# Graph attention on eight cores: a GpSimd power for the inverse root, fewer filler products, a new product order, later branches

**Profile.** One profiled execution on the slowest core, in us unless ns is written; L12 is line 12 of the kernel. 1 busy time (PEld: TensorE's weight loads), 2 busy tenths in 40 slices (PEclk: granted clock), 3 DMA queues, 4 the chain that ended last, 5 costly groups with the idle time before them and its releaser, 6 DMA issues.

```text
span 208.1 us, 4689 instructions; the slowest of 8 cores (205.9 to 208.1 us)
## 1 busy us (share of the span) xinstructions
PE 196.3 (94%) x1686; PEld 172.1 (83%) x1686; DVE 168.9 (81%) x562; ACT 157.5 (76%) x364; POOL 0.9 (0%) x9
## 2 busy tenths in 40 slices
PE   8099999999999999999999999999999999999990
PEld 8089988788888888888888888888888888888870
DVE  0478989999999999999999999999999663034451
ACT  2578899999989989998999899899989200044441
POOL 1000000000000000000000000000000000000000
PEclk9759999999999999999999999999999999999998
DMA  5999999999989977998798689675520000001111
GB/s 48 326 308 336 313 321 334 316 326 334 323 257 255 348 233 246 291 298 305 227 326 298 216 288 340 213 296 198 202 87 3 0 0 3 0 13 41 55 50 57
DMA packets 7658, 43.86 MB, mean 211 GB/s; under 512 B 848, under 2 KB 1872, under 8 KB 2640
## 3 DMA queue, kind: packets, MB, share of 16 engines
q1 hardware_dynamic: 7632, 43.52, 64.5%
HBM read 42.47 MB, written 1.05 MB: 209 GB/s over the span
## 4 chain that ended last, share of the span: by engine, by line
PE 77%; DMA 10%; ACT 6%; SPq 2%; DVE 1%; issue 1%; DVEq 0%
PE acc L949 24%; PE acc L946 24%; PE acc L947 24%; DMA arena<-adj_columns 10%; PE acc L981 4%; ACT arena L407 3%; ACT arena L439 1%; PE acc L972 1%; ACT arena L456 1%; SPq L348 1%; SPq L345 1%; DVE arena L691 1%; ACT act_out L419 0%; ACT act_out L425 0%; DVE dot_out L631 0%
## 5 line engine op out<-in xcount | busy, mean ns | idle before, releaser
L949 PE MATMUL acc<-arena 128*128 128x257 f16 x512 | 139.5, 275 | 0.0
L946 PE MATMUL acc<-arena 128*128 128x257 f16 x512 | 138.7, 272 | 0.6 <-DVE arena L691 0.6
L947 PE MATMUL acc<-arena 128*128 128x257 f16 x512 | 139.0, 272 | 0.0
L691 DVE SCALAR_TENSOR_TENSOR arena<-r_bc,u_word,arena 128x1024 f32<-128x1024 f32 (+1 forms) x65 | 82.1, 1263 | 5.0 <-PE acc L949 4.3
L407 ACT ACTIVATE arena<-arena 128x1024 bf16<-128x1024 int32 x64 | 66.6, 1042 | 1.1 <-DMA arena<-adj_columns 1.1
L946 PEld LDWEIGHTS acc<-arena 128*128 128x128 f16 x512 | 50.4, 98 | 7.6 <-DVE arena L691 1.4
L947 PEld LDWEIGHTS acc<-arena 128*128 128x128 f16 x512 | 49.6, 97 | 8.2
L949 PEld LDWEIGHTS acc<-arena 128*128 128x128 f16 x512 | 49.7, 97 | 6.5
L456 ACT ACTIVATE arena<-arena,value_scale 128x256 f16<-128x256 f32 x64 | 30.2, 494 | 0.0
L631 DVE SCALAR_TENSOR_TENSOR dot_out<-arena,wa_bc 128x256 bf16<-128x256 f32 x72 | 29.2, 416 | 1.1 <-ACT wa_bc L461 1.1
L679 DVE SCALAR_TENSOR_TENSOR arena<-arena,value_scale 128x256 f16<-128x256 f32 x64 | 29.6, 474 | 0.0
(11 more groups left out here) (64 smaller groups left out, 99.2 us busy)
## 6 DMA issues: line engine op xcount, KB each, us to landing
arena<-adj_columns SPq DMA_DIRECT2D x32, 1024.0 KB, 7.8
arena<-x_nodes SPq DMA_DIRECT2D x7, 1024.0 KB, 10.2
x_own<-x_nodes SPq DMA_DIRECT2D x4, 256.0 KB, 6.9
out_rows<-out_rows_sb SPq DMA_DIRECT2D x8, 128.0 KB, 1.8
score_sb<-w_columns_attn SPq DMA_DIRECT2D x1, 258.0 KB, 7.9
w_sb<-w_rows SPq DMA_DIRECT2D x1, 256.0 KB, 13.3
```

What stands on the lines that cost most here:

```text
L691: nc.vector.scalar_tensor_tensor(out=word[:, j % WORD_RING, rows], in0=r_bc[:, rows], scalar=u_word[:, j:j + 1], in1=mask[:, j % MASK_RING ...
L946: nc.tensor.matmul(sums, high, value_high, start=(j == 0), stop=False)
L947: last = nc.tensor.matmul(sums, rest, value_high, start=False, stop=False)
L949: last = nc.tensor.matmul(sums, high, value_rest, start=False, stop=(j == TILES - 1))
```

**Timings so far.**

| what | before |
|---|---|
| median of 3 runs | 209.05 us |
| the profiled execution: its own time | 209.9 us |
| its span on the slowest core (core 2), and on the eight cores | 208.1 us; 205.9 to 208.1 us |
| PE busy on core 2 | 196.3 us (94%) |
| DVE, ACT, POOL busy on core 2 | 168.9, 157.5, 0.9 us |
| granted TensorE clock, 5 to 10 and 10 to 15 us | 0.81 and 0.51 |
| granted TensorE clock, each stretch from 15 to 195 us | 1.00 |
| PE busy from 36 to 44 us: cores 2 and 6; cores 0, 1, 3, 4, 5 | 7.41 of 8 us; 8.00 of 8 us |
| store of a row block, issue to landing | 1.8 us |

**Computes.**

```
h   = relu(layernorm(x))                  # x: 8192 x 256, float32
h   = h @ W                               # W: 256 x 256
s1, s2 = h @ a1, h @ a2                   # attn = [a1; a2]
e   = leaky_relu(s1[:, None] + s2[None, :], 0.2)
e   = where(adj > 0, e, -9e15)            # adj: 8192 x 8192, int32
out = x + elu(softmax(e, axis=1) @ h)
```

**Change tried.** Four edits. The inverse root of a group's variances is now one GpSimd `pow` with -0.5, so DVE keeps 2 of the 13 small steps; those who used the 13th step wait for the power. The second filler goes from 22 to 14 products. The three products of a tile and row block go high by rest, high by high, rest by high. Every engine, not SyncE alone, waits for the last store before it branches.

```diff
-NORM_STEPS = 4 + 3 * NEWTON_STEPS
+NORM_STEPS = 2
-WARM_FIRST, WARM_SECOND, WARM_THIRD = 12, 22, 8
+WARM_FIRST, WARM_SECOND, WARM_THIRD = 12, 14, 8
...
         def in_general(eng, flag, hinted, general):
+            eng.wait_ge(out_stored, 16 * OWN)
             name = f"general_{eng.engine.value}"
...
                 sync.dma_start(out_dram[t], out_rows[:, t, :]).then_inc(out_stored, 16)
-            sync.wait_ge(out_stored, 16 * OWN)
...
+            pool.memset(neg_half[:, :], -0.5).then_inc(const_ready, 1)
+            pool.wait_ge(const_ready, 5)
...
+            for n in range(GROUPS):
+                pool.wait_ge(chain_step, chain_before(n) + NORM_STEPS)
+                pool.tensor_tensor(rstd[:, group_of(n)], var_eps[:, group_of(n)], neg_half[:, :], ALU.pow) \
+                    .then_inc(rstd_ready, 1)
...
-                elif i == 2:
-                    op = nc.vector.tensor_scalar(seed[:, g], var_eps[:, g].bitcast(I32), 1, None,
-                                                 ALU.logical_shift_right)
...
-                else:
-                    op = nc.vector.scalar_tensor_tensor(out=rstd[:, g], in0=newton[:, g], scalar=1.5,
-                                                        in1=rstd[:, g], op0=ALU.add, op1=ALU.mult)
...
             def finish_s2(p):
                 dve.wait_ge(s2_dotted, PARTS[p][1])
-                dve.wait_ge(chain_step, chain_normed(p))
+                dve.wait_ge(rstd_ready, max(p, 1))
...
             for k in range(GROUP):
                 dot_s1(k)
-                norm_step(0, next(steps))
             dve.wait_ge(s1_dotted, GROUP)
-            dve.wait_ge(chain_step, NORM_STEPS)
+            dve.wait_ge(rstd_ready, 1)
...
-                    if normed:
-                        norm_step(n, next(steps))
-                        if k == GROUP // 2:
-                            norm_step(n, next(steps))
+                    if more and k == GROUP // 2:
+                        norm_step(n, 0)
+                        norm_step(n, 1)
...
+                if "rest" in of:
+                    last = nc.tensor.matmul(sums, high, value_rest, start=False, stop=False)
                 if "high" in of:
                     nc.tensor.matmul(sums, high, value_high, start=(j == 0), stop=False)
-                    last = nc.tensor.matmul(sums, rest, value_high, start=False, stop=False)
-                if "rest" in of:
-                    last = nc.tensor.matmul(sums, high, value_rest, start=False, stop=(j == TILES - 1))
+                    last = nc.tensor.matmul(sums, rest, value_high, start=False, stop=(j == TILES - 1))
```

More of the change, by code:

```diff
@@ L46 @@
 LN_EPS = 1e-5
-RSQRT_SEED = float(0x5F3759DF)
-NEWTON_STEPS = 3
 MASKED = 9e15
@@ L100, in build_program @@
         ones = sb("ones", [PART, PART], FP32)
+        neg_half = sb("neg_half", [PART, GROUP], FP32)
         ln_weight = sb("ln_weight", [PART, 1], FP32)
@@ L114, in build_program @@
         var_eps = sb("var_eps", [PART, TILES], FP32)
-        seed = sb("seed", [PART, TILES], I32)
-        newton = sb("newton", [PART, TILES], FP32)
         rstd = sb("rstd", [PART, TILES], FP32)
@@ L210, in build_program @@
         chain_step = sem("chain_step")
+        rstd_ready = sem("rstd_ready")
         mean_ready = sem("mean_ready")
@@ L393, in _ @@
             pool.memset(ln_value[:, :], math.log(VALUE_SCALE)).then_inc(const_ready, 1)
-            pool.wait_ge(const_ready, 4)
+            pool.memset(neg_half[:, :], -0.5).then_inc(const_ready, 1)
+            pool.wait_ge(const_ready, 5)
             pool.affine_select(out=ident[:, :], in_=ident[:, :], compare_op=ALU.not_equal, fill=1.0, base=0,
                                pattern=[[-1, PART]], channel_multiplier=1).then_inc(const_ready, 1)
+            for n in range(GROUPS):
+                pool.wait_ge(chain_step, chain_before(n) + NORM_STEPS)
+                pool.tensor_tensor(rstd[:, group_of(n)], var_eps[:, group_of(n)], neg_half[:, :], ALU.pow) \
+                    .then_inc(rstd_ready, 1)
         @block.scalar
@@ L482, in _ @@
                 squares_by_act(1, k)
-            act.wait_ge(const_ready, 5)
+            act.wait_ge(const_ready, 6)
             act.wait_ge(s1_ready, 1)
@@ L707, in _ @@
             means(GROUP - 2, GROUP, FIRST_STEPS - 1)
-            steps = iter(range(NORM_STEPS))
-            for _ in range(NORM_STEPS - GROUP):
-                norm_step(0, next(steps))
+            for i in range(NORM_STEPS):
+                norm_step(0, i)
             for k in range(GROUP):
                 dot_s1(k)
-                norm_step(0, next(steps))
             dve.wait_ge(s1_dotted, GROUP)
-            dve.wait_ge(chain_step, NORM_STEPS)
+            dve.wait_ge(rstd_ready, 1)
             nc.vector.tensor_tensor(s1_own[:, :], raw_s1[:, :], rstd[:, 0:OWN], ALU.mult).then_inc(s1_ready, 1)
@@ L924, in _ @@
             keep_clock_up(WARM_SECOND)
-            pe.wait_ge(const_ready, 5)
+            pe.wait_ge(const_ready, 6)
             pe.wait_ge(r_word_ready, 2)
```

**Outcome.** Run time stayed within half a per cent, up by 0.31%.

| what | before | after |
|---|---|---|
| median | 209.18 us (8 runs, 209.03 to 209.48) | 209.77 us (8 runs, 209.46 to 210.15) |
| ratio to before, 95% interval | | 1.0031 [1.0019, 1.0044] |
| the profiled execution: time; spans of the cores | 209.9 us; 205.9 to 208.1 us | 209.46 us; 206.3 to 207.7 us |
| first product of the stream, median of the eight cores | 21.7 us | 20.4 us |
| last result written by DVE, slowest core shown | 204.12 + 0.43 = 204.55 us (core 2) | 201.18 + 0.42 = 201.60 us (core 0) |

The changed kernel is slower by 0.3%. The table already says where: its work ends 2.95 us sooner on the core that the page shows, and what follows the last result takes 2.5 us longer. All eight cores show the same two shifts, only with less gain in front (the last result came at 203.3 us before and 201.5 us after, as medians).

A forecast was written before the change was run, and what follows sets the result against it. On the slowest core TensorE waits for nobody from 41.7 us to the output tail, so its product stream passing that point sets the time. Gaining 0.4 to 1.0 less 0.1 against 209.05 gave 208.4 us, range 207.4 to 209.2.

The forecast's parts named there:

- At the end SP waited for the stores already; four more waits may cost 0.1 us.: End of the kernel: SyncE already waits for the last store, so waits on every engine may cost 0.1 us.
- The strongest way to a slower time: End: the other engines' branches, once hidden, stand behind the last store; at 1 us 209.6 us; slower had chance 0.14.
- The stream starts 1.6 to 1.9 us earlier.: Front: with a shorter filler and fewer DVE steps, TensorE's products, begun at 22.08 us, start 1.6 to 1.9 us earlier.
- the words of r: Front: the row factors' words, there at 18.46 us; DVE comes to them about 0.7 us sooner without small steps.
- Little of it reaches the end on the slowest core, 0.4 to 1.0 us.: Slowest core: late supply and ACT hold the eighth tile's word, so only 0.4 to 1.0 us is gained.
- the late adjacency transfer: Slowest core's supply: a transfer landing at 26.25 us, with the transfer engines full until then, holds ACT until 39.40.
- The power has over 4 us before it is needed.: GpSimd's inverse root: its result is claimed to have over 4 us to spare before it is needed.
- The product order leaves the pace.: TensorE's product stream: the new order leaves 24 matmuls at the same pace.

**Why the prediction was wrong.**

It forecast 208.4 us, faster, in a range up to 209.2; the kernel took 209.77 and was slower by 0.31% [0.19%, 0.44%]. **The main cause is DVE's way out of its branch, slow once no instruction block was fetched between its hint and the branch.** Taking 11 of 13 small steps from each of eight groups shortened DVE's code by 88 instructions, and its last block fetch moved from behind the hint (698 instructions started, the hint behind 669) to ahead of it (571 or 572, the hint behind 581); with the waits, the filler or the order changed alone it stayed at 698 started instructions on all 24 cores. From branch to drain DVE then took 3.8 us instead of 0.6 us (on the cores of the two pages), and since all engines now branch behind the last store, nothing covered it. Moving the hint alone to before the last fetch took the changed kernel from 209.77 to 206.62 us. Moving it behind the last fetch in the old code, with the same waits, cost 3.06 us. Neither half alone is slower: with the old waits put back, the changed kernel still had no block between hint and branch, DVE's 3.4 us ran beside the store, and it took 207.46 us; the old code with the new waits took 208.22 us.

The tie between fetch and branch is read from the traces. On the 40 cores of the five profiles with one q14 block between DVE's hint and its branch, DVE's drain came 0.63 us behind the branch; on the 24 cores of the three with none it came 2.9 to 4.0 us behind, and there one more q14 block was fetched behind DVE's branch (four instead of three). By what mechanism the two hang together was not shown.

Step by step:

- *"At the end SP waited for the stores already; four more waits may cost 0.1 us."* This step failed, and doubly. The waits are a gain of 0.9 us when a block is fetched between DVE's hint and its branch: put alone on the old kernel they took it from 209.15 to 208.22 us. The last store's packets then end 1.4 us behind the last result instead of 2.3, most likely because the store no longer shares the DMA with the other engines' instruction blocks; that reason is read from their coincidence. And the waits expose DVE's branch, which cost 3.1 us here. The prediction's 0.1 us stood on no row of a branch and made no difference between the engines; and it had no term for what taking steps out of DVE's code does to DVE's branch.
- *The strongest way to a slower time: branches that were hidden now stand behind the store, 209.6 us at 1 us.* The right place; that the time is near is luck, for the sum is another. PE, ACT and SP needed only 0.5 us, DVE needed 3.8, and in the old code with the same waits it needed 0.6.
- *The stream starts 1.6 to 1.9 us earlier.* Mis-sized: 1.3 us as the medians of the eight cores (21.7 to 20.4 us), 1.0 and 1.4 us in two more profiles with the same front. The shorter filler alone gave 1.0 us, after which TensorE waits for the words of r, and the sum had these too early: 0.7 us sooner by the prediction, 0.5 us as medians (18.1 to 17.6 us), 0.2 and 0.6 us in the other two profiles. They cannot come sooner than ACT lets them: s1 was written at 15.5 us, and ACT took its exponential at 16.66, behind the next group's statistics, which stand ahead of it in its order.
- *Little of it reaches the end on the slowest core, 0.4 to 1.0 us.* Failed on the small side. With the old waits put back the changed kernel took 207.46 us against 209.15, so 1.7 us reached the end. 1.0 us of it is what the shorter filler gave alone, and 0.3 us is what the order takes off TensorE's stream. The remaining 0.4 us are left for the power, which was not run alone; the start of the stream doesn't settle its share (medians of 20.3, 20.4 and 20.7 us in three profiles with it, 20.7 us with the shorter filler alone). The prediction took the late adjacency transfer as fixed whatever the start. It goes with the longer filler: in four profiles with 22 products in the second filler TensorE waited for a tile's word on 7 of 32 cores, in four with 14 on none of 32, and one of these four had nothing else changed. Why the transfer comes in time when the stream starts earlier stays open.
- *The power has over 4 us before it is needed.* Right: 1.65 us on GpSimd, from 10.99 to 12.64 us, for a product at 15.31 us.
- *The product order leaves the pace.* Nearly: 0.3 us of a stream of 179.

The sum as measured: 1.7 us of front and order gained, 0.9 us gained by the waits at the store, 3.1 us behind DVE's branch lost. That is 0.5 us lost, against 0.6 measured.

**What to carry to other kernels.**

Taking 88 instructions out of DVE's stream moved its last block fetch from behind its branch hint to ahead of it. After an edit that shortens or lengthens an engine's stream, look for an instruction fetch between the engine's hint and its branch, and at the time from branch to the next instruction, neither of which is in the busy rows. Here DVE's branch was fast (0.63 us) when one of its fetches fell between the two and slow (2.9 to 4.0 us) when none did, so try the hint ahead of the engine's last fetch, which was worth 3.15 us here; a missing fetch is a reason to look and no proof, for ACT and SP branched in 0.5 us without one. Work at the end can lose what covers it: DVE's 3.4 us ran beside the store while SyncE alone waited, and behind the store it cost 3.1 us. Before moving branches behind a store, read each engine's branch, not the one engine that already stands there.

**What the runs showed of the hardware.**

- With one q14 block fetched between hint and branch, DVE took 0.63 us from its branch to the next instruction on all 40 cores of five profiles; with none it took 3.4 to 3.9 us on the eight cores of the changed kernel, 2.9 to 3.4 us with the wait given back to SyncE alone, and 3.2 to 4.0 us in the old code with a late hint. PE, ACT and SP took 0.4 to 0.5 us in every profile.
- DVE's hint started no fetch by itself. With the hint at 199.4 us no block came until the branch at 205.4; with the hint at 150.9 us one came at 165.7, when DVE had started 572 of its instructions, where it came without the moved hint (571 or 572), and the branch was fast. What block a fetch brings isn't in the trace.
- The store of the last 128 KB with two q14 blocks fetched in the same stretch: its last packet 2.3 us behind the last result (core 2 before), against 1.4 us with none (core 7 with the waits alone). That the one causes the other wasn't tried.
- The same 1,536 products in another order took 0.3 us less: from the first of them to the last application of W 178.60 us against 178.90 (core 3). The two products that share their weights now follow each other in a row block; why that is faster wasn't tried.
